# Graph convolution over nearest neighbours: degree inverses turned by a matmul, one scaling inside a search, flags by the pair

### Which function is being tuned?

```python
d2 = sq[:, :, None] + sq[:, None, :] - 2.0 * jnp.einsum('bne,bme->bnm', emb, emb)
dist = jnp.sqrt(jnp.clip(d2, 0.0))
_, idx = jax.lax.top_k(-dist, K)
...
adj = knn_mask & (dist <= THRESHOLD)
adj = adj | jnp.eye(N, dtype=bool)[None]
adj_f = adj.astype(x.dtype)
X_lin = x_flat @ fc_w.T + fc_b
Dv = jnp.clip(jnp.sum(adj_f, axis=2), EPS, None)
De = jnp.clip(jnp.sum(adj_f, axis=1), EPS, None)
H_De_inv = adj_f / De[:, None, :]
S = H_De_inv @ adj_f.transpose(0, 2, 1) / Dv[:, :, None]
out_flat = S @ X_lin + x_flat
```

### What was edited?

- 1/Dv of an image (128 partitions x 8) is turned by a matmul with the identity into 8 rows of 128, copied out of PSUM by ScalarE (ahead of `t_high`), and stored as rows; before, each 4-byte element was stored by itself. Store and read-back stand later in the order of the DMA queue.
- The scaling of image 2 runs inside the search of tile 27 (`LAST_SCALE`), right behind the bound, before the flag of tiles 24 and 25 is read.
- The scaling of image 3 does the first bank before the other banks are complete.
- One flag matmul for a pair of tiles, its two sums compared with min; before, one for each tile, summed.
- The clips of Dv and De at 1e-9 are dropped (the degrees are at least 1).
- The first of the last stores and its Silu are halved.

```diff
-                    if b > 0 and t == 0:
+                    if b > 0 and t == 1:
+                        inverse_out(b - 1)
+                    if b > 0 and t == 3:
                         inverse_in(b - 1)
...
-                    if t == TILES - 1 and b < B - 1:
-                        inverse_out(b)
...
             def inverse_out(b):
-                sp.wait_ge(s["rdv_ready"], b + 1)
-                sp.dma_start(inv_rows[b, :].rearrange("(t p) -> p t", p=P), rdv[:, b, :],
-                             allow_slow_non_contiguous=True).then_inc(s["rdv_out"], 16)
+                sp.wait_ge(s["inv_copied"], b + 1)
+                sp.dma_start(inv_rows[b, :].rearrange("(t p) -> t p", p=P), inv[TURN:TURN + TILES, b % 2, :])\
+                    .then_inc(s["rdv_out"], 16)
...
             def flag(k):
+                if k not in TAIL_OF:
+                    return
+                i = TAIL_OF[k]
+                n = len(GROUPS[i])
                 pe.wait_ge(s["marked"], k + 1)
...
-                pe.matmul(flag_at(g), marks[:, k % THRS:k % THRS + 1], one_b[:, :], start=k in LEAD,
-                          stop=k in TAIL_OF, skip_group_check=True).then_inc(s["flagged"], 1)
+                if i >= FLAGS:
+                    pe.wait_ge(s["flag_read"], i - FLAGS + 1)
+                a = GROUPS[i][0] % THRS
+                pe.matmul(flag_at(i, n), one_b[:, :], marks[:, a:a + n], start=True, stop=True,
+                          skip_group_check=True).then_inc(s["flagged"], 1)
...
+            def turn_inverse(b):
+                pe.wait_ge(s["rdv_ready"], b + 1)
+                if b > 0:
+                    pe.wait_ge(s["inv_copied"], b)
+                pe.matmul(misc[TURN:TURN + TILES, 2 * TILES:2 * TILES + P], rdv[:, b, :], ident, start=True, stop=True,
+                          skip_group_check=True).then_inc(s["turned"], 1)
...
+            def copy_inverse(b):
+                if b > 1:
+                    act.wait_ge(s["rdv_out"], 16 * (b - 1))
+                act.wait_ge(s["turned"], b + 1)
+                act.activation(inv[TURN:TURN + TILES, b % 2, :], misc[TURN:TURN + TILES, 2 * TILES:2 * TILES + P], ACT.Copy)\
+                    .then_inc(s["inv_copied"], 1)
...
                 limit(k)
+                if k == LAST_SCALE:
+                    scale_t(B - 2)
                 for g in RELEASE[k]:
                     read_flag(g)
                 ahead(10, CHUNKS)
...
             def scale_t(b):
-                dve.wait_ge(s["h_used"], TILES * (b + 1))
                 if b > 0:
                     dve.wait_ge(s["t_lo"], 2 * b)
                     dve.wait_ge(s["t_hi"], 2 * b)
-                full = TILES // T_BLOCKS
...
-                    cols = pt[:, banks, C:n * (C + 1):C + 1]
-                    ins = dve.tensor_scalar(rde[:, js].rearrange("p (a n) -> p a n", n=n), cols, DEG_EPS, None, ALU.max)
-                link(ins)
-                link(dve.reciprocal(rde[:, :], rde[:, :]))
+                if b == B - 1:
+                    dve.wait_ge(s["bank_summed"], 1)
+                    inverse_de(0, T_BLOCKS)
+                    scale_blocks(*T_GROUPS[0][0])
+                dve.wait_ge(s["h_used"], TILES * (b + 1))
+                inverse_de(T_BLOCKS if b == B - 1 else 0, TILES)
...
+            def inverse_de(first, end):
+                for bank in range(first // T_BLOCKS, -(-end // T_BLOCKS)):
+                    n = min(T_BLOCKS, TILES - bank * T_BLOCKS)
+                    ins = dve.reciprocal(rde[:, bank * T_BLOCKS:bank * T_BLOCKS + n], pt[:, bank, C:n * (C + 1):C + 1])
+                link(ins)
...
             def invert_dv(b):
-                link(dve.tensor_scalar(rdv[:, b, :], cs[:, b, :], DEG_EPS, None, ALU.max))
-                dve.reciprocal(rdv[:, b, :], rdv[:, b, :]).then_inc(s["rdv_ready"], 1)
+                dve.reciprocal(rdv[:, b, :], cs[:, b, :]).then_inc(s["rdv_ready"], 1)
...
-        SILUS = [(b, a, z) for b in range(B) for a, z in ([(0, HALF), (HALF, N)] if b == 0 else
-                                                          parts(b) if b == B - 1 else [(0, N)])]
+        FIRST = [(0, HALF // 2), (HALF // 2, HALF), (HALF, N)]
+        SILUS = [(b, a, z) for b in range(B) for a, z in (FIRST if b == 0 else parts(b) if b == B - 1 else [(0, N)])]
```

More of the change, by code:

```diff
@@ L26 @@
 GROUP = 4
-GN_EPS, BN_EPS, DEG_EPS = 1e-5, 1e-5, 1e-9
+GN_EPS, BN_EPS = 1e-5, 1e-5
 assert GN_EPS == BN_EPS
@@ L32 @@
 NEAR = 18
+LAST_SCALE = (B - 1) * TILES + 3
 THRS = 8
-FLAGS = 4
+FLAGS = 3
 XBUFS = 3
@@ L54 @@
 SECOND = P // 2
+TURN = 3 * E
 LAST_IN = -float(np.nextafter(np.float32(100), np.float32(200))) / 2
 FIRST_OUT = -float(np.nextafter(np.float32(-2 * LAST_IN), np.float32(200))) / 2
-UNDER = 2 * P - 0.5
-UNDER_LAST = P - 0.5
+UNDER = P - 0.5
 UNDER_BITS = int(np.float32(UNDER).view(np.int32))
-UNDER_LAST_BITS = int(np.float32(UNDER_LAST).view(np.int32))
 STEEP = 2.0 ** 80
@@ L159, in build @@
         rdv = sb("rdv", [P, B, TILES])
+        inv = sb("inv", [P, 2, P])
         rde = sb("rde", [P, TILES])
@@ L177, in build @@
                  "x_hi x_res x_mid "
-                 "x_lo limited signed marked flagged flag_read noise_made key_used h_ready h_used t_scaled t_hi "
-                 "t_lo widened widened_last gvar_in bn_var rdv_ready rdv_out dvb_in spread dvb_made o_ready o_used y_ready step slow_step stats_done bn_sd "
+                 "x_lo limited signed marked flagged flag_read noise_made key_used h_ready h_used bank_summed t_scaled t_hi "
+                 "t_lo widened widened_last gvar_in bn_var rdv_ready turned inv_copied rdv_out dvb_in spread dvb_made o_ready o_used y_ready step slow_step stats_done bn_sd "
                  "bn_affine silu_done summed filler_set").split()
@@ L190, in build, with flag_at @@
         T_GROUPS = [[(0, 3), (3, 1)], [(4, 2), (6, 2)]]
-        def flag_at(g):
-            row = g % FLAGS * (P // FLAGS)
-            return misc[row:row + 1, 0:1]
+        def flag_at(g, n):
+            row = g % FLAGS * (E)
+            return misc[row:row + 1, 0:n]
         def least_at(g):
-            row = g % FLAGS * (P // FLAGS)
+            row = g % FLAGS * (E)
             return least[row:row + 1, 0:1]
@@ L271, in out_bank @@
             return (pt if b == B - 1 else po)[:, i, 0:z - a]
-        SILUS = [(b, a, z) for b in range(B) for a, z in ([(0, HALF), (HALF, N)] if b == 0 else
-                                                          parts(b) if b == B - 1 else [(0, N)])]
-        SUMS = [(b, a, z) for b in range(B) for a, z in parts(b)]
+        FIRST = [(0, HALF // 2), (HALF // 2, HALF), (HALF, N)]
+        SILUS = [(b, a, z) for b in range(B) for a, z in (FIRST if b == 0 else parts(b) if b == B - 1 else [(0, N)])]
+        SUMS = [(b, a, z) for b in range(B) for a, z in (FIRST if b == 0 else parts(b))]
         def silus_before(b, z):
@@ L414, in flag @@
             def flag(k):
+                if k not in TAIL_OF:
+                    return
+                i = TAIL_OF[k]
+                n = len(GROUPS[i])
                 pe.wait_ge(s["marked"], k + 1)
-                if k in LEAD and LEAD[k] >= FLAGS:
-                    pe.wait_ge(s["flag_read"], LEAD[k] - FLAGS + 1)
-                g = LEAD[k] if k in LEAD else LEAD[k - 1]
-                pe.matmul(flag_at(g), marks[:, k % THRS:k % THRS + 1], one_b[:, :], start=k in LEAD,
-                          stop=k in TAIL_OF, skip_group_check=True).then_inc(s["flagged"], 1)
+                if i >= FLAGS:
[3 more added lines that the diff above has]
+                          skip_group_check=True).then_inc(s["flagged"], 1)
             def scatter(k):
@@ L439, in scatter @@
                                        stop=(t == TILES - 1 and q == PIECES - 1), skip_group_check=True)
+                    if k == ALL - 1 and j == T_BLOCKS - 1:
+                        mm.then_inc(s["bank_summed"], 1)
                 mm.then_inc(s["h_used"], 1)
@@ L524, in _ @@
                         group_variances(2, 2, B)
+                    if b > 0 and t == SCALE_STEPS[b]:
+                        turn_inverse(b - 1)
                     if (b, t) in GATHER:
@@ L627, in mark @@
                 if k >= THRS:
-                    act.wait_ge(s["flagged"], k - THRS + 1)
+                    act.wait_ge(s["flagged"], [k - THRS in g for g in GROUPS].index(True) + 1)
                 act.activation(marks[:, k % THRS:k % THRS + 1], cs[:, b, t:t + 1], ACT.Sigmoid, scale=-STEEP,
@@ L667, in _ @@
                     if b > 0 and t == SCALE_STEPS[b] + 1:
+                        copy_inverse(b - 1)
                         t_high(b - 1)
@@ L880, in read_flag @@
                 i = LEAD[g[0]]
-                dve.wait_ge(s["flagged"], g[-1] + 1)
-                dve.tensor_copy(least_at(i), flag_at(i)).then_inc(s["flag_read"], 1)
+                dve.wait_ge(s["flagged"], i + 1)
+                if len(g) == 2:
+                    both = flag_at(i, 2)
```

(27 more changed lines are left out.)

### What did one profiled run look like?

How to read it: one execution, slowest core, us unless ns; L and a number is a source line. 1 busy time by engine, 2 the same in 40 slices (tenths; PEclk the granted TensorE clock), 3 DMA queues, 4 the chain that set the end, 5 groups by cost and what they waited for, 6 DMA issues and landing times.

```text
span 187.8 us, 4116 instructions
## 1 busy us (share of the span) xinstructions
PE 157.8 (84%) x1264; PEld 102.8 (55%) x1264; DVE 148.6 (79%) x891; ACT 115.2 (61%) x217; POOL 78.5 (42%) x96
## 2 busy tenths in 40 slices
PE   7788998899997993989999989999946999999100
PEld 2223632356565660557778647766726788989000
DVE  1767899899999963995969689795999874299873
ACT  2145679999879961985556988355963523062091
POOL 1003029408991850084442769471516138542100
PEclk9999999999999999699999999999995899999955
DMA  6811000062242820871505218961409392610048
GB/s 182 284 52 1 2 3 0 1 116 64 53 113 57 61 56 0 160 123 5 113 4 114 32 26 147 138 93 23 112 1 61 14 265 61 141 33 0 0 157 291
DMA packets 44411, 14.84 MB, mean 79 GB/s; under 512 B 41816, under 2 KB 42456, under 8 KB 44384
## 3 DMA queue, kind: packets, MB, share of 16 engines
q1 hardware_dynamic: 43520, 14.14, 38.0%
q10 hardware_dynamic: 864, 0.40, 0.8%
HBM read 4.02 MB, written 2.13 MB: 33 GB/s over the span
## 4 chain that ended last, share of the span: by engine, by line
PE 44%; DVE 33%; issue 8%; ACT 7%; another core or an unknown queue 2%; DMA 2%; POOL 1%; DVEq 1%; ACTq 0%; POOLq 0%
PE pt L437 16%; DVE cand L840 15%; PE po L462 13%; PE pg L411 10%; DVE cwork L858 4%; DVE top L855 3%; ACT key L609 2%; DMA x_sb<-x 2%; DVE xn L1041 2%; DVE top L862 2%; DVE t L934 1%; ACT left L559 1%; PE po L398 1%; ACT xn L685 1%
## 5 line engine op out<-in xcount | busy, mean ns | idle before, releaser
L840 DVE MAX8 cand<-key 128x8 f32<-128x64 f32 x512 | 81.1, 211 | 1.6 <-ACT key L609 1.2
L437 PEld LDWEIGHTS pt<-xp,H 128*128 128x128 bf16 x768 | 46.0, 100 | 20.2 <-issue 17.8
L437 PE MATMUL pt<-xp,H 128*128 128x128 bf16 (+1 forms) x768 | 50.4, 224 | 4.1 <-DVE t L934 4.1
L609 ACT ACTIVATE key<-pg 128x512 f32<-128x512 f32 x64 | 34.5, 590 | 26.3 <-PE pg L411 22.1
L411 PE MATMUL pg<-right,left 64*128 64x512 f32 x128 | 42.7, 655 | 7.4 <-ACT key L609 6.6
L732 POOL CAST wide<-HT 128x1024 fp32r<-128x1024 bf16 x31 | 31.4, 1043 | 29.5 <-PE po L462 22.0
L618 ACT ACTIVATE H<-key,bound 128x1024 bf16<-128x1024 f32 x32 | 36.6, 1145 | 9.9 <-DVE bound L876 9.4
L462 PE MATMUL po<-wide,tp 128*128 128x512 f32 x96 | 26.1, 417 | 0.6 <-ACT tp L637 0.6
L411 PEld LDWEIGHTS pg<-right,left 64*128 64x128 f32 x128 | 13.1, 187 | 14.7 <-ACT key L609 10.7
L462 PEld LDWEIGHTS po<-wide,tp 128*128 128x128 f32 x96 | 18.0, 198 | 4.3 <-issue 0.7
L710 POOL TENSOR_TENSOR xr<-x,xp 128x512 f32<-128x512 f32 x8 | 9.0, 1128 | 22.4 <-ACT xp L599 22.4
(11 more groups left out here) (94 smaller groups left out, 186.9 us busy)
## 6 DMA issues: line engine op xcount, KB each, us to landing
out<-xn SPq DMA_DIRECT2D x7, 256.0 KB, 2.1
dvb<-inv_rows SPq DMA_DIRECT2D x3, 512.0 KB, 4.9
x_sb<-x SPq DMA_DIRECT2D x1, 1024.0 KB, 6.1
x_sb<-x SPq DMA_DIRECT2D x1, 512.0 KB, 3.7
HT<-H SPq DMA_TRANSPOSE x32, 3.1
x_sb<-x ACTq DMA_DIRECT2D x1, 256.0 KB, 3.2
x_sb<-x SPq DMA_DIRECT2D x1, 256.0 KB, 3.5
out<-xn SPq DMA_DIRECT2D x2, 128.0 KB, 2.5
```

What stands on the lines that cost most here:

```text
L437: mm = pe.matmul(pt[:, j // T_BLOCKS, at:at + wide], lhs, x_cols(b, t, q, wide), start=(t == 0 and j % T_BLOCKS == 0 and q == 0), stop=(t ...
L609: act.activation(key[:, k % KEYS, cols], pg[:, h, :], ACT.Copy).then_inc(s["drained"], 1)
L840: ins = dve.max(cand[:, k % 2, c, :], key[:, k % KEYS, c * CHUNK:(c + 1) * CHUNK])
```

### What were the times without the change?

| | |
|---|---|
| time, median of 3 | 189.75 us (189.44 to 194.4) |
| the profiled execution | 189.62 us, of which the span is 187.8 us |
| TensorE busy | 157.8 us (84%) |
| VectorE busy | 148.6 us (79%) |
| ScalarE busy | 115.2 us (61%) |
| GpSimd busy | 78.5 us (42%) |
| chain that ended last | TensorE 44%, VectorE 33%, issue 8%, ScalarE 7% |
| mean granted clock of TensorE | 0.947 |

### What happened to the run time?

Faster: a run takes 3.4% less time than it did.

| | before | after |
|---|---|---|
| time, median | 189.74 us (189.44 to 194.4, 4 runs) | 183.15 us (183.11 to 183.22, 4 runs) |
| ratio to before | 1 | 0.966, 95% interval 0.964 to 0.968 |
| profiled execution, span | 189.62 us, 187.8 us | 183.22 us, 181.4 us |
| mean granted clock of TensorE | 0.947 | 0.963 |

The kernel became 6.6 us faster; the forecast was 187.6 us, with 185.9 as its lower end. Some executions of any of these kernels are slow ones, in many of which the granted clock falls near 20 us already and which take some 4 us more: they explain the upper ends of the ranges, and all ratios, and the times given for the experiments, leave them out.

What follows compares the result with a forecast made beforehand. VectorE alone was taken to bound image 2 from 130.72 us until tile 24's product at 142.65, then TensorE to 164.5. Terms 1.1 + 0.3 + 0.4 + 0.5 - 0.2 = 2.1 us gave 187.6 us, range 185.9 to 189.4.

Steps and rivals of the forecast that it cites:

- the chain has no transpose in it, so I count nothing: Row store of 1/dv lets transposes go earlier (old store issued at 135.7 us, read-back 147.7); counted as no gain.
- TensorE starts earlier on tile 24: Image 2, wait ahead of tile 24's product: TensorE starts near 141.5 instead of 142.65 us, 1.1 us earlier.
- Scaling half of image 3's first part ahead: Tail: saves some 0.7 us to t_hi, but spread matmuls fill TensorE till 166.34 us, so only 0.3 us counts.
- Flag pairs: One flag matmul a pair saves 0.09 us each where TensorE is the chain: near 0.4 us.
- Clips in images 0 and 1: Dropping the clips in images 0 and 1 gives perhaps 0.5 us.
- Halved first store: At the end: splitting the first Silu costs some 0.2 us, as ScalarE is in the chain there.
- The clock, left open at 1 to 2 us: Outside the sum: a shorter TensorE wait may spare the halved clock and the 24 matmuls' 2.74 us; 1 to 2 us.
- The chance for over 2% faster: Whole kernel: faster by over 2% 0.11, within 2% 0.86, slower by over 2% 0.03.

### Why was the forecast too small?

The change made the kernel 3.4% faster, 189.74 to 183.15 us, where 187.6 was forecast with a range of 185.9 to 189.4. The main cause is a store that was counted as nothing. Turned into rows, it spared the engines a wait near 71 us, and 3.4 of the 6.6 us were gained there, more than the 2.1 us of the whole sum. The summed terms came to 1.7 to 2.4 us, close to the forecast only because one that gave nothing and others that gave more evened out.

**The step that failed: "the chain has no transpose in it, so I count nothing".** The new store of 1/dv was weighed only by what waits for it, the transposes behind it in the DMA queue. But the old store, 1024 elements of 4 bytes each beside the next in DRAM, took 11.6 us to land, long after its packets were over, and while its landing was outstanding the signals of other engines came late as well: ScalarE idled 3.75 us and VectorE 2.88 us, both for semaphore updates of instructions that had ended 3 us and more before, and both went on at 74.8 us, with the landing. With this stretch gone, the scaling of image 0 and its first split lay 7.9 instead of 11.3 us apart: 3.4 of the 6.6 us. That the landing is late by the neighbouring addresses, and not by the number of elements, was shown on the old kernel: with each element 256 bytes from the next, the same store landed in 2.5 to 3.0 us, the idle stretch was gone, and the kernel took 0.986 of its time. That no wait for the store is needed was shown on the new kernel: with a spare dense store of the same size, which nothing waits for, it took 186.4 us instead of 183.1 to 183.4, and with one of 4096 elements 189.2. Most of the first of these prices could also be the clock's, since the same spare store with elements 256 bytes apart took 185.4 to 186.6 us; in the traces the dense one took some 2 us more than the spread one in the stretch where engines were held. Waits of the kind that the profile calls "remote" stood on an engine in six of the eight kernels with a dense element-wise store of 1/dv or a spare one, and in none of the eleven without; they ended 9 to 16 us after such a store was issued. So a late landing can hold the engines and need not: in the old kernel it did so for one image of three.

The cue was in the profile before the change: the chain of waits had a piece of 4.04 us at 70.86 us called "another core or an unknown queue", in a program of one core, which ended with the landing of that store. The forecast had even read the other half, a store at 135.7 us whose read-back went at 147.7. A piece of that name was no noise here, but a signal that came late, and it is worth asking which transfer ended with it.

The Trainium skill, on its page DMA: Bandwidth & Descriptors (rules for kernel authors), says that a last dimension that isn't contiguous becomes one descriptor per element, and under Specifications that a transfer under 512 bytes is done as read-modify-write. The case agrees that the element-wise store is slow, with 11.6 us; but by this rule alone elements 256 bytes apart would be as slow, and they landed in 2.5 to 3.0 us. The same page says, of writes between cores (back-pressure in remote DMA), that stalled writes stall the other queues of the same DMA engine. The late signals would fit a stall of that kind inside one core, but no run shows one; how a store keeps back the signals of ScalarE and VectorE stays open.

**Whether a late landing holds the engines, and where, changes with the placement.** With the store only moved two transposes later in the queue (its read-back three) the old kernel took 0.986 of its time, and with only the flags paired 0.982, in both cases with the same dense store; with the old store put back into the new kernel the hold hit image 1 instead of image 0 (VectorE 5.3 us). So single parts tested on the old kernel mislead: flag pairs gave 3.4 us there, and 0.1 to 0.7 us in the new kernel.

**The terms of the sum, measured.**
- TensorE starts earlier on tile 24, since image 2 is scaled inside a search and clips are dropped, forecast 1.1 us: 1.4 us by the traces (from the bound of tile 24 to that of 27, dv's clip, 0.4; from there to the product, order and De's clip, 1.0). Alone on the old kernel the move gave 0.9 us, undone in the new one it cost 0.7 to 1.0 us.
- Scaling half of image 3's first part ahead, forecast 0.3 us: 0.6 us by the traces, 0.4 to 0.7 by the run without it. The matmuls that spread 1/dv do limit the gather now, as forecast.
- Flag pairs, forecast 0.4 us: 0.1 to 0.7 by the run without them. The 0.4 us that the traces gain between the split of image 1 and the bound of tile 24 are not theirs: that stretch takes 12.42 us with or without pairs, 12.87 in the old kernel, and 12.52 in the old kernel with the turned rows alone. They go with the rows, for a reason that isn't shown.
- Clips in images 0 and 1, forecast 0.5 us: nothing. The term took VectorE for the last wait there without a row that shows it. With rows and flag pairs in and the clips kept, t was split at 76.10 and 108.54 us, in the changed kernel without clips at 76.19 and 108.63; dropping the clips alone gave a ratio of 0.995, all of it later.
- Halved first store, forecast to cost 0.2 us: 0.3 to 0.4 us by the traces; with it undone the kernel took 0.1 to 0.4 us less.
- The clock, left open at 1 to 2 us: 0.6 us. The 24 matmuls behind the wait took 2.74 us as before, so the shorter wait didn't spare them. TensorE's wait ahead of tile 24 shrank from 4.14 to 2.72 us, the granted clock fell to 1.2 GHz all the same (0.50 from 138 to 140 us), but was back sooner, and the twelve gather matmuls took 3.22 instead of 3.82 us. With fillers in that wait it stayed at 2.4 GHz and the 24 took 1.55 us, but only 0.5 us more came of it: TensorE then waited 0.84 us for the marks of the next tile, which come after VectorE's next search.

The other fall, from 76 to 84 us, is of a run and not of a kernel: 0.79 or 1.00 with the same program up to there, worth 1.6 to 1.9 us. All four runs of the new kernel in the first comparison were spared it (mean clock 0.963 or 0.964), and on another chip it took 183.43 and 185.34 us, the second with a mean clock of 0.956. So 3.4% is the gain where the clock stays up there, and 2 us less where it falls. What decides on this fall isn't shown.

The chance for over 2% faster was put at 0.11. It rested on a sum of visible work; the largest idle stretch shared by two engines had no part in it.

**A faster version.** Sixteen filler matmuls ahead of tile 24, seven ahead of image 0's gather, and the first store whole: 182.42 us (182.22 to 182.92), 0.7 us below the changed kernel, with a ratio of 0.963 to the old one (0.957 to 0.968). The intervals of the two ratios overlap; that it is faster than the changed kernel is likely and not shown.

### What carries over to other kernels?

Avoid writing single 4-byte elements side by side into DRAM from 128 partitions in the middle of a kernel, even where nobody waits for them soon: here it took 9 to 12 us to land and could hold other engines. Turn them first (a matmul of 0.28 us and a copy of 0.27 us) and write rows, or spread them out. When a profile has a wait on an unknown releaser, look for the transfer that lands at its end before summing anything else. Test a part of a change within the changed kernel as well as on the old one, since a hold elsewhere can move.

### What did the runs show of the hardware that was not expected?

- A dense element-wise store of 4 KB took 11.6 us to land, though the DMA engines moved nothing from 70 us to its landing at 74.8, and one with each element 256 bytes from the next 2.5 to 4.0 us. The opposite direction was never slow: the read of 1024 norms, one element at a time, landed in 2.5 us at the median of the kernel before.
- A store behind such a one lands late too: the 8 rows of 1/dv let their read-back go 4.3 us after their issue in the changed kernel, without a wait for them, and 12.0 us after it behind 4096 dense elements, with a wait of 3.1 us.
- VectorE waited 2.88 us for a signal of its own instruction, which had ended 3.1 us before it went on.
- A wait of 2.72 us instead of 4.14 didn't spare TensorE its clock (0.50 from 138 to 140 us), but 1.92 us of matmuls in that wait did: the granted clock stayed at 1.00 from 134 to 144 us instead of 0.83.
